# Linear attention and a ternary feed-forward layer on one core: the first k and q projected unsplit and per chunk, splits and comparisons moved, two orders swapped

**Profile.** How to read it: one execution, slowest core, us unless ns; L and a number is a source line. 1 busy time by engine, 2 the same in 40 slices (tenths; PEclk the granted TensorE clock), 3 DMA queues, 4 the chain that set the end, 5 groups by cost and what they waited for, 6 DMA issues and landing times.

```text
span 293.7 us, 5342 instructions
## 1 busy us (share of the span) xinstructions
PE 264.1 (90%) x2032; PEld 250.8 (85%) x2032; DVE 228.4 (78%) x403; ACT 151.3 (52%) x224; POOL 133.7 (46%) x93
## 2 busy tenths in 40 slices
PE   7978969991999999999999999869999999998971
PEld 7866849990999989989999999859989999997960
DVE  3798795997396796998868599996879867557873
ACT  4588935735254655554834453714464454432742
POOL 0389543436417335439445345460645345112552
PEclk9999999997799999999999999988999999999996
DMA  6947011000046010000000000000000000100002
GB/s 225 370 156 252 16 38 37 3 0 0 2 146 177 0 36 2 1 2 0 2 1 2 0 3 0 3 0 0 2 0 2 0 2 0 39 0 2 25 11 71
DMA packets 9016, 11.99 MB, mean 41 GB/s; under 512 B 502, under 2 KB 6432, under 8 KB 8992
## 3 DMA queue, kind: packets, MB, share of 16 engines
q1 hardware_dynamic: 8992, 11.67, 12.1%
HBM read 10.61 MB, written 1.05 MB: 40 GB/s over the span
## 4 chain that ended last, share of the span: by engine, by line
PE 55%; DVE 15%; ACT 5%; issue 4%; POOL 1%; POOLq 0%; DVEq 0%; ACTq 0%
PE ps L495 13%; PE ps L374 9%; PE ps L461 7%; PE ps L463 6%; PE ps L531 5%; PE ps L442 4%; PE ps L480 3%; PE ps L547 2%; ACT by_sin L652 2%; DVE by_cos L924 2%; PE ps L405 2%; DVE at_lo L976 2%; DVE by_cos L916 2%; PE ps L467 1%; DVE qf L935 1%
## 5 line engine op out<-in xcount | busy, mean ns | idle before, releaser
L1279 POOL TENSOR_TENSOR q_lo<-qf,q_hi 128x512 fp32r<-128x512 f32 x31 | 46.9, 1514 | 72.0 <-ACT q_hi L652 71.9
L1274 POOL TENSOR_TENSOR by_sin<-by_sin,cos_sin 128x1024 f32<-128x1024 f32 x19 | 47.3, 2488 | 27.8 <-ACT by_sin L652 27.6
L495 PE MATMUL ps<-wo_hi,at_lo 128*128 128x256 f32 x124 | 36.9, 297 | 14.7 <-DVE at_lo L976 8.0
L652 ACT ACTIVATE at_hi<-ps 128x512 fp32r<-128x512 f32 x31 | 18.6, 599 | 60.3 <-PE ps L480 60.3
L374 PE MATMUL ps<-xc_lo,w_hi 128*128 128x256 f32 x160 | 45.6, 285 | 3.6 <-POOL w_lo L1267 2.2
L652 ACT ACTIVATE by_sin<-ps 64x1024 f32<-64x1024 f32 x38 | 38.8, 1021 | 17.1 <-PE ps L374 16.6
L374 PE MATMUL ps<-xc_hi,w_hi 128*128 128x256 f32 x160 | 45.2, 282 | 0.0
L374 PE MATMUL ps<-xc_hi,w_lo 128*128 128x256 f32 x160 | 45.2, 282 | 0.0
L463 PE MATMUL ps<-state,qf 128*128 128x129 f32 x224 | 43.3, 275 | 0.0
L495 PEld LDWEIGHTS ps<-wo_hi,at_lo 128*128 128x128 f32 x124 | 24.5, 198 | 17.1 <-DVE at_lo L976 9.8
L916 DVE TENSOR_TENSOR by_cos<-ps,cos_sin 128x1024 f32<-128x1024 f32 x18 | 22.0, 1220 | 19.8 <-ACT by_sin L652 19.7
(11 more groups left out here) (130 smaller groups left out, 660.7 us busy)
## 6 DMA issues: line engine op xcount, KB each, us to landing
raw_ffn<-wo_t SPq DMA_DIRECT2D x4, 512.0 KB, 4.8
raw_ffn<-wq_t SPq DMA_DIRECT2D x3, 512.0 KB, 8.2
raw_ffn<-w_t SPq DMA_DIRECT2D x2, 682.0 KB, 4.9
xt<-x_t SPq DMA_DIRECT2D x4, 256.0 KB, 5.8
cos_sin<-tables SPq DMA_DIRECT2D x4, 256.0 KB, 4.7
x_all<-x_seq SPq DMA_DIRECT2D x1, 1024.0 KB, 6.4
out<-x_all SPq DMA_DIRECT2D x8, 128.0 KB, 1.7
raw_ffn<-w_t SPq DMA_DIRECT2D x1, 570.0 KB
```

Source lines behind the costliest of these rows:

```text
L495: last = nc.tensor.matmul(y_ps[:, c, :], ap[:, h * P:(h + 1) * P], wp[:, hh, :], start=(hh == 0 and m == 0 and c == 0), stop=(hh == HEADS ...
L652: return nc.scalar.activation(out_ap, in_ap, ACT.Copy)
L1274: nc.gpsimd.tensor_tensor(by_sin[u % 2][:, :, :], by_sin[u % 2][:, :, :], sin, ALU.mult).then_inc(g_sin, 1)
L1279: nc.gpsimd.tensor_tensor(q_lo[n % 2][:, :, :], qf[(GROUPS * pair + g) % 2][:, :, c * P:(c + 1) * P], q_hi[n % 2][:, :, :].bitcast(F32), A ...
```

**Old kernel.**

| what | value |
|---|---|
| median of 3 runs | 296.89 us (296.62 to 297.74) |
| the profiled execution's own time | 295.49 us |
| its span in the trace | 293.7 us |
| mean granted TensorE clock | 0.974 |
| TensorE matmul busy | 264.1 us, 90% |
| VectorE busy | 228.4 us, 78% |
| ScalarE busy | 151.3 us, 52% |
| GpSimd busy | 133.7 us, 46% |

**Reference program.**

```python
def layer(x, Wq, Wk, Wv, Wo, w1, w3, w2):          # x 1 x 1024 x 256, all float32
    q, k, v = x @ Wq.T, x @ Wk.T, x @ Wv.T         # 16 heads of 128; k and v have 4, each used by 4 heads
    q, k = rope(q), rope(k)                        # q * cos + rotate_half(q) * sin
    qf, kf = elu(q) + 1, elu(k) + 1
    state, z = 0, 0
    for s in range(1024):                          # causal linear attention
        state, z = state + outer(kf[s], v[s]), z + kf[s]
        out[s] = (qf[s] @ state) / (qf[s] @ z + 1e-6)
    x = layernorm(x + out @ Wo.T)
    w1q, w3q, w2q = ternary(w1), ternary(w3), ternary(w2)   # clip(round(w / mean|w|), -1, 1) * mean|w|
    return layernorm(x + (silu(x @ w1q.T) * (x @ w3q.T)) @ w2q.T)
```

**Change tried.**

- The first k and q (pair 0) are projected from unsplit float32 x and weights, each chunk into a bank of its own, and rotated, exponentiated and split chunk by chunk. Wk is loaded in two halves; the loads are reordered.
- The low halves of Wk, Wq0 and the Wo pieces 7, 8 and 9 are made by GpSimd instead of VectorE; the splits by ScalarE move to other slots.
- In pair 0 the units 3 and 4 are projected, swapped and rotated later, units 3 and 4 inside slots 0 and 2. The raw v of chunk 1 goes to the bank of the scores.
- In every slot TensorE does the transposes of the attention output before the next attention products, and VectorE makes the low half (`split_attn`) before the scaling (`normalise`).
- The comparisons of the ternary weights move: w2's from slot 22 to 18, `ternary(0)` from slot 21 to 22; they have byte buffers of their own.
- The second-layer sum of the last pair has a bank of its own. The warm-up has 10 matmuls instead of 14.

```diff
-WARM_UP = 14
+WARM_UP = 10
-        y2_ps = ps[:, 2, :].rearrange("p (s d) -> p s d", s=2)
+        y2_ps = [ps[:, 3 if b == PAIRS - 1 else 2, :].rearrange("p (s d) -> p s d", s=2) for b in range(PAIRS)]
+        def chunk_ps(u, c):
+            return ps[:, 6 * u + c, :].rearrange("p (r t) -> p r t", r=REP)
-        HIGH = [K, K, Q0, Q0, Q1, Q2, Q3, 6, V, 7, 8, 9]
-        BY_POOL = [Q1, Q2, Q3]
-        BY_DVE = [K, K, Q0, Q0, 6, 7, V, 8, 9]
+        HIGH = [K, Q0, Q1, Q2, Q3, 6, 7, 8, V, 9]
+        BY_POOL = [K, Q0, Q1, Q2, Q3, 7, 8, 9]
+        BY_DVE = [6, V]
...
-            load_piece(K)
-            load_piece(Q0)
+            for k in range(KT):
+                sp.dma_start(raw_piece(K)[:, k, :], wk_t[k * P:(k + 1) * P, :]).then_inc(s_k[k], 16)
             load_cs(0)
-            for i in (Q1, Q2, Q3, V):
+            for i in (Q0, Q1, V, Q2):
                 load_piece(i)
             sp.dma_start(const[:, :], tables[:, 0:2 * P]).then_inc(s_const, 16)
+            load_piece(Q3)
...
+            def project_raw(u):
+                pe.wait_ge(s_xt[0], 16)
+                if u:
+                    loaded(pe, Q0)
+                for c in range(2):
+                    for k in range(KT):
+                        if u == 0 and c == 0:
+                            pe.wait_ge(s_k[k], 16)
+                        for h in range(REP):
+                            last = nc.tensor.matmul(chunk_ps(u, c)[:, h, :],
+                                                    raw_piece(PIECE_OF_UNIT[u])[:, k, h * P:(h + 1) * P],
+                                                    xt[0][:, k, chunk_of(c)], start=(k == 0 and h == 0),
+                                                    stop=k == KT - 1, skip_group_check=True)
+                    last.then_inc(p_u if c else p_u0[u], 1)
...
-                if j == 0 and b:
+                if j == 0 and b == PAIRS - 1:
+                    pe.wait_ge(v_xl, PAIRS)
+                elif j == 0 and b:
                     pe.wait_ge(f_r, b)
...
-                attend(n)
                 if n:
                     turn_attn(n - 1)
+                attend(n)
...
-            for u in (0, 1, 2):
-                project(u, 0)
-                project(u, 1)
-            project_v_raw(0)
-            project(3, 0)
-            project(3, 1)
+            project_raw(0)
+            project_raw(1)
+            project_v_raw(0)
+            project_v_raw(1)
+            project(2, 0)
+            project(2, 1)
...
             # VectorE, each slot
+                if n >= 2:
+                    split_attn(n - 2)
                 if n:
                     normalise(n - 1)
-                if n >= 2:
-                    split_attn(n - 2)
                 mask(n)
...
-                if n == 21:
-                    ternary(0, raw1)
-                if n == 22:
+                if n == 18:
                     below_w2(0)
                     below_w2(1)
...
             # VectorE, before the slots
-            for i in (K, Q0):
-                split_weight(i, 0)
-                split_weight(i, 1)
-            first_times_sin()
-            times_cos(0)
-            rotated(0)
-            times_cos(1)
-            feature(0)
-            rotated(1)
-            first_k_low()
-            feature(1)
+            first_k_times_sin(0)
+            first_times_cos(0, 0)
+            first_rotated(0, 0)
+            first_k_times_sin(1)
+            first_feature(0, 0)
+            first_times_cos(0, 1)
+            first_rotated(0, 1)
+            first_times_cos(1, 0)
+            first_k_low(0)
+            first_rotated(1, 0)
+            first_feature(0, 1)
+            first_times_cos(1, 1)
+            first_feature(1, 0)
             first_q_low()
+            first_rotated(1, 1)
+            first_feature(1, 1)
             times_cos(2)
+            first_k_low(1)
...
             # GpSimd, each slot
+                if n == 0:
+                    split_weight(Q3)
-                if j == 0:
+                if (n == 1) if pair == 0 else (j == 0):
                     times_sin(unit(pair, 3))
-                if j == 1:
+                if (n == 2) if pair == 0 else (j == 1):
                     times_sin(unit(pair, 4))
+                if n == 2:
+                    split_weight(7)
...
+                if n == 3:
+                    split_weight(8)
...
+                if n == 4:
+                    split_weight(9)
...
             # GpSimd, before the slots
+            split_weight(K)
+            split_weight(Q0)
+            first_q_times_sin(0)
             split_weight(Q1)
-            times_sin(1)
+            first_q_times_sin(1)
             split_weight(Q2)
-            split_weight(Q3)
             times_sin(2)
```

More of the change, by code:

```diff
@@ L118, in build @@
         T2 = T2_at.rearrange("p (j n) -> p j n", n=DM)
-        below_at = raw[:, res_at + 2 * DM:2 * PIECE].bitcast(mybir.dt.uint8)
-        below_of = [below_at[:, 0:N1], below[:, :]]
+        bytes_at = [a.bitcast(mybir.dt.uint8) for a in (xt[0][:, :, :].rearrange("p k t -> p (k t)"),
+                                                        raw[:, res_at + 2 * DM:2 * PIECE],
+                                                        xt[1][:, :, :].rearrange("p k t -> p (k t)"))]
+        below_of = [a[:, 0:n] for a, n in zip(bytes_at, (N1, N1, N2))]
         g_at = w_hi[:, 3 * PIECE:6 * PIECE].rearrange("p (b n) -> p b n", n=PT)
@@ L141, in unit_ps, with v_ps @@
             return ps[:, b:b + 2, :].rearrange("p a (r t) -> p (a r) t", r=2)
+        def v_ps(chunk):
+            return score_ps if chunk == 1 else misc_ps
         def attn_parts(n):
@@ L162, in build @@
         s_x = sem("x_loaded")
+        s_k = [sem(f"first_weight_half_loaded{i}") for i in range(KT)]
         s_w = [sem(f"weight_slot_loaded{i}") for i in range(7)]
@@ L168, in build @@
         p_v = sem("v_projected")
+        p_u0 = [sem(f"first_chunk_projected{u}") for u in range(2)]
         p_kn = sem("k_natural_ready")
@@ L182, in build @@
         a_ex = sem("exp_ready")
+        a_sh0 = sem("first_q_chunk_swapped")
+        a_ex0 = [sem(f"first_chunk_exp_ready{u}") for u in range(2)]
+        a_kh0 = sem("first_k_chunk_high_split")
         a_qh = sem("q_high_split")
@@ L198, in build @@
         v_sin = sem("first_unit_times_sin")
+        v_cos0 = [sem(f"first_chunk_times_cos{u}") for u in range(2)]
+        v_ro0 = [sem(f"first_chunk_rotated{u}") for u in range(2)]
+        v_qf0 = [sem(f"first_chunk_feature_ready{u}") for u in range(2)]
         v_cos = sem("unit_times_cos")
@@ L230, in build @@
         g_sin = sem("unit_times_sin")
+        g_sin0 = sem("first_q_chunk_times_sin")
         g_ql = sem("q_low_split")
@@ L267, in loaded, with chunk_of @@
         def loaded(eng, i):
+            if i == K:
+                for k in range(KT):
+                    eng.wait_ge(s_k[k], 16)
+                return
             eng.wait_ge(s_w[SLOT[i]], 32 if i in (7, 8, 9) else 16)
-        def split_count(order, i, part=1):
-            first = order.index(i) + 1
-            return first + (part if order.count(i) == 2 else 0)
         def wait_split(eng, i):
-            eng.wait_ge(a_w, split_count(HIGH, i))
+            eng.wait_ge(a_w, HIGH.index(i) + 1)
             if i in BY_POOL:
-                eng.wait_ge(g_w, split_count(BY_POOL, i))
+                eng.wait_ge(g_w, BY_POOL.index(i) + 1)
             else:
-                eng.wait_ge(v_w, split_count(BY_DVE, i))
+                eng.wait_ge(v_w, BY_DVE.index(i) + 1)
+        def chunk_of(c):
+            return slice(c * P, (c + 1) * P)
         def states_before(n):
@@ L367, in project @@
                     for k in range(KT):
[L368 to L371, removed]
+                        if u < UNITS + 2 and h == 0 and k == 0:
                             wait_split(pe, piece)
@@ L380, in project_v_raw @@
                 pair, c = divmod(chunk, 2)
[L381 to L385, removed]
+                loaded(pe, V)
+                if chunk == 2:
+                    pe.wait_ge(a_v, 1)
+                    pe.wait_ge(s_xt[1], 16)
                 for k in range(KT):
-                    last = nc.tensor.matmul(misc_ps, xt[pair][:, k, c * P:(c + 1) * P], raw_piece(V)[:, k, :],
+                    last = nc.tensor.matmul(v_ps(chunk), xt[pair][:, k, c * P:(c + 1) * P], raw_piece(V)[:, k, :],
                                             start=(k == 0), stop=(k == KT - 1))
@@ L429, in scores @@
                     pe.wait_ge(v_ql, 1)
+                    pe.wait_ge(a_kh0, 1)
                     pe.wait_ge(v_kl, 1)
+                    pe.wait_ge(a_v, 2)
                 else:
                     pe.wait_ge(g_ql, n)
-                if g == 0 and c == 0:
+                if n == 1:
+                    pe.wait_ge(a_kh, 1)
+                    pe.wait_ge(v_kl, 2)
+                elif n and g == 0 and c == 0:
                     pe.wait_ge(a_kh, pair + 1)
-                    if pair:
```

(173 more changed lines are left out.)

34 lines of the change are left out of this document (9 added, 25 removed).

**Predicted.** TensorE was taken to bound the middle of the kernel, so only its holes could give time. The terms came to 16 us, less 2.5 us for new waits: 13.5 us, about 283.5 us, range 277.5 to 290.

**After the run.** The kernel now needs 5.3% less time.

The changed kernel takes 280.78 us (median of 4 runs, 280.6 to 282.75) against 296.75 us (median of 4 runs, 296.57 to 297.74), a ratio of 0.947 with a 95% interval of 0.9423 to 0.9518. The profiled execution of after took 280.64 us, that of before 295.49 us, 1.3 us under its median; so the spans, 278.8 and 293.7 us, differ by 14.9 us and the medians by 16.0.

A forecast was written before the change was run, and what follows sets the result against it.

The forecast's parts named there:

- the wait for a low half of Wo: At 66.78 us the output projection waits 6.7 us; GpSimd making these splits earlier, with the clock, gives 8.2 us back.
- the waits for `at_lo`: Waits of 8.0 us in all, 2.7 us the longest; reordering and moved comparisons shorten them, counted at 4 us.
- the start: Before any projection: raw projection needs only the loads, VectorE begins about 3 us sooner; counted at 2.5 us.
- new waits: Waits the change would add, no place given; 2.5 us taken off the summed gain.
- The bank for the last sum: Last second-layer sum, nearly all on the tail: a separate bank removes at most 1.3 us.
- The rival: First slots: in-order GpSimd holds up q's low halves, scores wait, clock falls, about 299 us; chance of slower 0.07.

**Why the prediction was right, and where its steps were not.**

The forecast was 283.5 us in a range from 277.5 to 290; measured were 280.78 us. By slots of the two traces, the wait for a low half of Wo gave 7.9 us (forecast 8.2), the waits for `at_lo` 5.9 us in slots 22 to 24 (forecast 4 in all) and the end 1.5 us (forecast 1.3). For the start 2.5 us were added and for new waits 2.5 us taken off; at slot 6 the changed kernel was 0.5 us behind. That these two terms cancelled in the traces too was luck, as neither had its size right.

**The main cause was named and nearly sized.** The kernel before waited 6.7 us for the low half of a Wo piece, which VectorE made late, and ran twelve matmuls behind it in 2.90 us instead of 1.42 us (the wait begins at 66.94 us; the forecast had 66.78 us). The forecast was 8.2 us back. Given to GpSimd alone, in the kernel before, these splits took the time from 297.32 to 290.0 us, 7.3 us less; given back to VectorE alone, in the changed kernel, they brought 291.23 us in place of 280.78 us, with a wait of 6.3 us and the twelve matmuls in 2.90 us again. So the gain is the removal of this wait and of the low clock behind it. It is more in the second direction, where the profiled execution had another wait, of 3.3 us, behind a rotation on VectorE that collided with GpSimd. That wait doesn't hang on these splits alone: with the comparisons put back instead, one execution had it too, 3.58 us, in code that is the changed kernel's. Whether it explains the whole surplus isn't shown.

**The start was priced at 2.5 us for a wrong reason.** The step was that raw k and q, chunk by chunk, let VectorE begin sooner, and that the lead lasts. VectorE began 2.75 us sooner (7.80 against 10.55 us) and the first scores came 3.6 us sooner, but at slot 6 the changed kernel was 0.5 us behind. Most of the lead was work put off: one projection, 3.1 us of TensorE, had moved from ahead of the first scores to behind them, for which the forecast had taken off only about 0.5 us. And VectorE's operations got longer beside a busier GpSimd: of the first five rotations in the slots three took 2.2 to 2.3 us, in the kernel before one, against 1.22 us otherwise. With everything but the start the kernel took 284.04 us, which looked like the 2.5 us. But with VectorE then making the low half of the next x before two other operations, and still with the old start, it took 279.28 us (on another chip; the ratios to the kernel before are 0.9538 and 0.9441, the change's is 0.947). The step that failed is that the lead lasts; the start as such is worth nothing that the runs can show. The changed kernel happens to have that low half ahead of the feature in the same slot.

**The waits for at_lo were priced at 4 us for two causes together; the gain is mostly one's.** The causes named were the two swapped orders (the transposes ahead of the attention products, the low half ahead of the scaling) and, for the longest wait, the comparisons of w2 that moved. Slots 22 to 24 gave 5.9 us in the trace. With the comparisons put back alone these slots took 4.3 us longer in the one execution that was profiled, and the time was 283.92 us, the median of three runs (0.9549 of before, against 0.947). With the two orders put back alone it was 282.07 us, ratio 0.9477, hardly apart from the change, and the slots still gave 5.4 us. The term missed two things. Before, the clock had fallen there too: the twelve matmuls behind the wait of 2.7 us took 2.86 us. And the comparisons were long only where they stood: 4.3 us beside GpSimd, in the kernel before as in the run that put them back, and 1.2 us four slots earlier.

**The bank for the last sum** was given at most 1.3 us; the lead grew by 1.5 us from slot 31 to the end and the wait of 1.3 us went. No run tried it alone, but the traces agree: from the scores of slot 31 to the end it takes 38.4 to 38.6 us in the six kernels that have the bank, whichever other part was put back, and 40.0 us in the two that don't, the kernel before and the one with only the Wo splits moved. The new byte buffers came and went with the bank.

**The new waits** were a flat 2.5 us. The trace shows one of 1.5 us for the low half of x1 ahead of the transposes, which is gone when the two orders are put back, and five of 0.6 to 1.4 us in slots 0 to 5, 5.5 us together.

**The rival**, GpSimd holding up the low halves of q, didn't come about. GpSimd had little left, 15.41 us busy of 19 from 41 to 60 us, but none of TensorE's listed waits names q's low half; the one unnamed wait ahead of scores, 1.4 us in slot 2, stands behind a low half of q for which GpSimd itself had waited 1.8 us on ScalarE. What the rival missed is the other price of a busier GpSimd: VectorE's operations with two operands in SBUF got longer.

**What to carry to other kernels.**

Price the holes of the busiest engine, with the low clock behind each, and ask which of the other engines' operations stands last ahead of each hole; moving or handing over those operations gave nearly all of the gain here, and an earlier start none that the runs show. When work goes from VectorE to GpSimd, look for VectorE operations on SBUF operands that will then run beside it, and put what TensorE waits for ahead of the rest. And before a part of a change is credited with a difference, see in which slot the difference arises.

**What the runs showed of the hardware.**

- VectorE and GpSimd take turns on some operations. The rotation with both operands in SBUF took 1.22 us beside an idle GpSimd and 3.39 us when begun 0.12 us after a GpSimd multiplication of 2.43 us; the multiplication by cosines, with one operand in PSUM, stayed at 1.21 to 1.23 us in every trace, with GpSimd at work beside it or not. The Trainium skill's page "SBUF — State Buffer", section "Who interferes with whom", says that a VectorE instruction with two SBUF inputs contends with a GpSimd instruction that reads SBUF, and that copies, casts and `tensor_scalar` can contend when they enter a 2-port mode. The trace agrees for the rotation, by these durations, and for `tensor_scalar` by the comparisons, 1.2 us beside a GpSimd operation of 128x2 and 4.3 us beside operations on whole tiles; which mode they ran in the traces don't show.
- The granted clock has two levels here. Behind the idle 6.7 us twelve matmuls took 2.90 us, elsewhere 1.42 us, the lower level of 1.2 GHz against 2.4. The Trainium skill's page "TensorE: Matmul & The Clock Gate", Part 1, names these two states; the ratio of 2.04 agrees.
- The length of a wait didn't tell whether the clock fell. Two waits of the kernel before were alike, 2.64 us up to 40.92 us and 2.66 us up to 196.52 us: behind the first the clock stayed at 1.00, behind the second it was 0.58 from 196 to 200 us. The kernel before, stretches in the usual columns:

```profile
41.00:46.00 5.00, 5.00 (x41) 4.87 (x42) 4.76 (x9) 1.12 (x2) 0.65 (x1) 1.00 0.19 57
...
196.00:200.00 4.00, 3.48 (x16) 3.48 (x17) 3.75 (x4) 0.00 (x0) 0.00 (x0) 0.58 0.00 0
```
